# A fused conv and attention kernel: two casts move to ScalarE, the convolution chain is cut differently, and token shifts become matmuls

## The chip, the cores and the metric

The kernel runs on one core of one Trainium2 chip. The metric is the device time of one execution in microseconds; it is 363.76 us before the change (median of three runs, 363.28 to 363.76).

## The reference

The input is x, eight images of 16 x 16 tokens with 32 channels, in fp32. Five stages follow one another:

1. A deformable convolution: x is normalised and projected; a depthwise 3x3 convolution, a layer norm and a GELU give, for each token, 8 groups x 9 points of offsets and softmax weights. At each point the projected image is sampled bilinearly, weighted, summed over the points and projected again; x is added.
2. A convolution block with batch norms and hard swish: a 1x1 convolution, then twice (1x1, 3x3, residual sum), a concatenation with a second 1x1 branch, a leaky ReLU, a last 1x1 convolution:

```
trunk = hard_swish(bn(cv1(y)))
for m in 0, 1:
    trunk = trunk + hard_swish(bn(conv3x3(hard_swish(bn(conv1x1(trunk))))))
out = hard_swish(bn(cv4(leaky(bn([cv3(trunk), cv2p(y)])))))
```

3. A layer norm and a causal linear attention over the 256 tokens of an image.
4. A token norm, then a mixture of spectral filters: a long causal convolution along the tokens, with 32 x 32 matrices for each tap.
5. A token norm and a softmax attention, a token norm and a mixture of eight experts of which two are used, and the output.

## The kernel before, in words

Every engine has its own program, in an order that is written out by hand; semaphores tie them together (`wait_ge`, `then_inc`). The tensors lie either by channel (partition = 4 images x 32 channels, 512 columns = 2 x 256 tokens) or by token (partition = 128 tokens).

**Sampling (main loops of all engines, `chunks`).** An image has 9 x 256 = 2304 points, cut into four chunks of 512 and one of 256; eight images make 40 chunks q. VectorE's loop per chunk is two products (`times_tent_x`, L671), the residual of the image before (L678, once an image), `tent_y` of the chunk two ahead (mhat, L664), two more products. TensorE makes the four sums over rows (L1223), the sums over columns (L1235), replicates the points of the chunk two ahead in two steps (L1207, L1209), and turns the points of the next image (L1193). ScalarE reads the replicated points (`tent_parts`: above L996, two tents L1001) and rounds mhat (`high_part`, L1008); GpSimd ends the tents (L486) and computes the low part of mhat (L490).

**Units.** The point weights of image u ("unit u") are made while the image two before it is sampled. VectorE finds the largest logit at chunk 1 of that image (`best_logit`, `LOGIT_AT`), ScalarE takes the exponential (`exponent`), VectorE normalises at chunk 3 (`normalise`, `HIGH_AT`) and the values are then split into three bf16 parts: VectorE casts the high part (L714), GpSimd subtracts it (rest, L501), VectorE casts the middle part a chunk later (L719, `MID_AT`), GpSimd subtracts again (low part, L506). Units 0 and 1 are made ahead of the loop or at its start. On GpSimd, chunks 4, 7, 8 and 9 also carry a mixing of filter matrices (`MIX_AT`, L514) that TensorE's taps matmuls (L1300) wait for.

**Convolutions.** From L1318 on TensorE and VectorE take turns: `conv` (L1308) writes a PSUM bank, `hard_swish6` reads it in three steps (batch norm L732, relu L738, product L741), L748 adds the result to trunk, and the next `conv` waits for `conv_ready`. `keep_clock` (L1134) issues matmuls on a constant tile whose results nobody reads. GpSimd meanwhile clears hid_pad, val2, q_sel, u_hi and u_lo (L522 to L526), without waiting for anything but the last projection.

**Token shift and spectral filter.** `token_norm(0)` writes each normalised token four times side by side (tok_4, L831). TensorE transposes the 16 blocks of 128 tokens (L1407), so each of four groups of 32 partitions holds the channels of the same tokens. Group j of u_hi and u_lo must hold them 4 j tokens later: ScalarE and VectorE therefore read each group of 32 partitions by itself, at its own column (`shifted_half`): eight roundings to u_hi (L1087 on ScalarE, L843 on VectorE) and eight subtractions to u_lo (L851). Then the spectral matmuls run (L1430): for the first half of the tokens with u_hi, then with u_lo, and the same for the second half.

## Time and profile before

| what | value |
| --- | --- |
| median of three runs | 363.76 us |
| the profiled execution | 363.75 us |
| its span, first to last instruction | 361.6 us |
| mean granted TensorE clock | 0.981 |
| TensorE matmul busy | 329.0 us (91%) |
| TensorE weight load busy | 222.7 us (62%) |
| VectorE busy | 248.0 us (69%) |
| ScalarE busy | 169.9 us (47%) |
| GpSimd busy | 142.3 us (39%) |

The span is the time from the first to the last instruction on the core; the execution is longer by 2.15 us. Busy time is counted from an instruction's start to its end; matmuls overlap, and `keep_clock` counts as busy. In the rows PE is TensorE's matmuls, DVE is VectorE, ACT ScalarE and POOL GpSimd; L671 is line 671 of the kernel. A matmul in fp32 shows as two passes. In a timeline an entry in brackets is the idle time of the engine ahead of the row, with the instruction that ended it. "The chain of waits" is the chain of work that ended last, followed back from the last instruction to whatever released each step.

### The profile page before, as it was taken

What the parts mean: (1) busy time and instruction counts of PE and PEld (TensorE: products, weight loads), DVE (VectorE), ACT (ScalarE), POOL (GpSimd) and SP (SyncE); (2) the same over time, 40 slices, a digit from 0 to 9 for tenths busy, and PEclk for the clock granted to TensorE, in tenths of its full rate; (3) what the DMA queues carried; (4) which work ended last, traced back from release to release, by engine and by line L of the source; (5) the groups of instructions that cost most, each with busy time, mean ns of one, the idle gap of its engine ahead of it and who ended that gap; (6) DMA issues with size and microseconds to landing.
All of it is one profiled execution on the core that took longest, in us unless ns stands there. A gap on an engine that the chain in (4) does not pass through costs nothing.

```text
span 361.6 us, 6278 instructions
## 1 busy us (share of the span) xinstructions
PE 329.0 (91%) x2286; PEld 222.7 (62%) x2286; DVE 248.0 (69%) x488; ACT 169.9 (47%) x334; POOL 142.3 (39%) x176
## 2 busy tenths in 40 slices
PE   8998598999999899998998887979998999999886
PEld 7477344434444444434444347757997999889876
DVE  4579388879788798878866654363859923465586
ACT  2354746657577575656758520005027303394410
POOL 3507566977558384664969744000000000000000
PEclk9999679999999999999999998999999999999999
DMA  5530200000100004910000013000000000000000
GB/s 176 197 48 2 93 23 1 32 29 3 51 2 32 29 25 83 142 23 0 4 1 2 0 35 132 2 0 1 2 0 2 0 2 2 1 2 0 2 1 29
DMA packets 23711, 10.92 MB, mean 30 GB/s; under 512 B 20929, under 2 KB 21953, under 8 KB 23425
## 3 DMA queue, kind: packets, MB, share of 16 engines
q1 hardware_dynamic: 23681, 10.53, 12.5%
q8 instruction: 18, 0.29, 0.4%
q14 instruction: 12, 0.10, 0.1%
HBM read 8.03 MB, written 2.49 MB: 29 GB/s over the span
## 4 chain that ended last, share of the span: by engine, by line
PE 58%; DVE 23%; ACT 9%; issue 6%; POOL 2%; DMA 1%; DVEq 0%; SPq 0%; ACTq 0%
PE PS L1223 12%; PE PS L1235 8%; PE PS L1430 5%; PE PS L1207 5%; DVE prod L671 4%; PE PS L1134 3%; PE PS L1308 3%; DVE u_lo L851 3%; ACT rows L988 2%; PE PS L1156 2%; PE PS L1300 2%; DVE mhat L664 2%; PE PS L1251 2%; PE PS L1492 2%; PE PS L1529 1%
## 5 line engine op out<-in xcount | busy, mean ns | idle before, releaser
L671 DVE SCALAR_TENSOR_TENSOR prod<-tent_x,PS 128x512 f32<-128x512 f32 (+1 forms) x160 | 92.8, 626 | 2.8 <-PE PS L1223 1.0
L1001 ACT ACTIVATE tent_x<-PS 128x512 f32<-128x512 f32 (+1 forms) x80 | 44.4, 555 | 46.5 <-PE PS L1209 46.0
L486 POOL TENSOR_SCALAR tent_x<-tent_x 128x512 f32<-128x512 f32 (+1 forms) x80 | 45.8, 580 | 40.2 <-ACT tent_x L1001 38.4
L1223 PE MATMUL PS<-mhat_hi,img_hi 64*128 64x512 f32 (+1 forms) x160 | 53.5, 504 | 4.9 <-DVE prod L671 3.8
L1134 PE MATMUL PS<-idle 128*128 128x128 f32 x394 | 51.4, 286 | 1.0 <-POOL idle L457 1.0
L1134 PEld LDWEIGHTS PS<-idle 128*128 128x128 f32 x394 | 49.2, 201 | 3.8 <-issue 2.6
L490 POOL TENSOR_TENSOR mhat_lo<-mhat,mhat_hi 128x512 fp32r<-128x512 f32 (+1 forms) x40 | 47.9, 1197 | 5.2 <-ACT mhat_hi L1008 2.6
L664 DVE SCALAR_TENSOR_TENSOR mhat<-PS,above 128x512 f32<-128x512 f32 (+1 forms) x40 | 25.4, 636 | 27.3 <-PE PS L1209 26.2
L1223 PE MATMUL PS<-mhat_hi,img_lo 64*128 64x512 f32 (+1 forms) x160 | 41.1, 397 | 0.0
L1235 PE MATMUL PS<-prod,deform 128*32 128x512 f32 (+1 forms) x320 | 39.2, 562 | 0.1
L1223 PE MATMUL PS<-mhat_lo,img_hi 64*128 64x512 f32 (+1 forms) x160 | 38.1, 379 | 0.0
L1223 PEld LDWEIGHTS PS<-mhat_hi,img_hi 64*128 64x128 f32 x160 | 23.0, 191 | 24.5 <-DVE prod L671 13.5
L1207 PE MATMUL PS<-rows,tables 56*128 56x512 bf16 (+1 forms) x80 | 29.9, 373 | 8.7 <-ACT rows L988 3.6
L1207 PEld LDWEIGHTS PS<-rows,tables 56*128 56x128 bf16 x80 | 7.5, 94 | 45.4 <-issue 25.1
L1209 PE MATMUL PS<-rows,tables 34*128 34x512 bf16 (+1 forms) x80 | 30.1, 377 | 0.0
L1008 ACT ACTIVATE mhat_hi<-mhat 128x512 fp32r<-128x512 f32 (+1 forms) x40 | 23.6, 589 | 8.5 <-DVE mhat L664 5.2
L996 ACT ACTIVATE above<-PS 128x512 f32<-128x512 f32 (+1 forms) x40 | 22.0, 550 | 5.2 <-PE PS L1209 5.2
L1223 PEld LDWEIGHTS PS<-mhat_lo,img_hi 64*128 64x128 f32 x160 | 22.1, 192 | 2.6
L988 ACT ACTIVATE rows<-PS 98x1024 bf16<-98x1024 bf16 (+1 forms) x24 | 18.9, 793 | 5.0 <-PE PS L1193 5.0
L1223 PEld LDWEIGHTS PS<-mhat_hi,img_lo 64*128 64x128 f32 x160 | 19.9, 193 | 0.3
L1193 PE MATMUL PS<-ident,parts 128*98 128x128 bf16 x144 | 12.5, 224 | 2.9 <-DVE yA L678 2.7
L1091 ACT ACTIVATE spec_sum<-PS 32x256 f32<-32x256 f32 (+2 forms) x16 | 6.0, 377 | 18.6 <-PE PS L1430 18.3
(287 smaller groups left out, 546.6 us busy)
## 6 DMA issues: line engine op xcount, KB each, us to landing
taps<-taps_dram SPq DMA_DIRECT2D x16, 120.0 KB, 4.2
cblock<-cblock_dram SPq DMA_DIRECT2D x1, 1585.5 KB, 6.4
mix<-mix_dram SPq DMA_DIRECT2D x1, 1462.0 KB, 6.2
taps_dram<-taps_half SPq DMA_DIRECT2D x4, 256.0 KB, 2.1
taps_dram<-taps_half SPq DMA_DIRECT2D x4, 224.0 KB, 2.3
deform<-deform_dram SPq DMA_DIRECT2D x1, 788.5 KB, 6.8
img<-m_plus_dram SPq DMA_DIRECT2D x1, 512.0 KB
img<-m_minus_dram SPq DMA_DIRECT2D x1, 512.0 KB
```

The source lines that it names most:

```text
L486: nc.gpsimd.tensor_scalar(tent, tent, -1.0, 1.0, ALU.mult, ALU.add).then_inc(tent_ready, 1)
L490: nc.gpsimd.tensor_tensor(mhat_lo[:, q % NBUF, 0:w], mhat[:, q % 2, 0:w], mhat_hi[:, q % NBUF, 0:w].bitcast(F32), ALU.subtract).then_inc(m ...
L664: V.scalar_tensor_tensor(mhat[:, q % 2, 0:w], PS[:, REP_M, 0:w], 0.0, above[:, 0:w], ALU.max, ALU.min).then_inc(mhat_ready, 1)
L671: V.scalar_tensor_tensor(prod[:, q % 2, 2 * k + half, 0:w], tent_x[:, q % NBUF, half, 0:w], 0.0, PS[:, SUM + 2 * k + half, 0:w], ALU.max, ...
L988: A.activation(rows[:, b % 2, p0 * T:p1 * T], PS[0:LANES, tr_bank(b, i), :].bitcast(BF16)[:, 0:(p1 - p0) * T], ACT.Copy).then_inc(rows_rea ...
L1001: A.activation(tent_x[:, q % NBUF, half, 0:w], PS[:, REP_X, 0:w], ACT.Abs).then_inc(dist_x_ready, 1)
L1008: A.activation(mhat_hi[:, q % NBUF, 0:w], mhat[:, q % 2, 0:w], ACT.Copy).then_inc(mhat_hi_ready, 1)
L1134: M.matmul(PS[:, bank, 0:P], idle[:], idle[:], start=True, stop=True)
L1207: M.matmul(PS[:, REP_M, 0:w], s_(("above", "below")[second])[0:M_ROWS, :], rows[0:M_ROWS, b % 2, o:o + w], start=True, stop=True)
L1209: M.matmul(PS[:, REP_X, 0:w], s_(("x0", "x1")[second])[X_ROW:LANES, :], rows[X_ROW:LANES, b % 2, o:o + w], start=True, stop=True).then_inc ...
L1223: last = M.matmul(PS[:, SUM + 2 * k + half, 0:w], image[g, b, k, :], points[g, q % NBUF, 0:w], start=(i == 0), stop=(i == 2))
L1235: last = M.matmul(PS[c * C:(c + 1) * C, ACC, 0:w], d_("pick_g"), prod[:, q % 2, c, 0:w], start=(k == 0), stop=(k == NCH - 1))
```

## The change

**Casts.** For units 2 to 7 the high cast and the middle cast move from VectorE to ScalarE. Both stand between `tent_parts` and `high_part`: the high cast one chunk after `HIGH_AT`, the middle cast two chunks after it. GpSimd's two subtractions for these units come one chunk later than before, in the same place of a chunk. A new semaphore, weighted_ready, tells ScalarE that VectorE has normalised.

**Convolutions.** In the second block the 1x1 convolution is accumulated in PSUM from two matmuls, one of trunk and one of the block's result, so the sum into trunk is done beside it; the second sum is not made at all, as cv3 is taken of trunk and of the result in turn. In the last hard swish ScalarE computes a sixth of the batch norm's result while VectorE computes the relu; the multiplication by a sixth at the end goes. GpSimd clears q_sel after the second step of the chain and only the 32 columns of padding of u_hi and u_lo, after the fourth.

**Shift.** tok is written once (tok_n). A tile `shifter` holds 16 columns of zeros and the identity. One matmul takes the 32 columns of an image's tokens as weights and 128 columns of `shifter`, begun 4 j columns early, as the moving operand, and writes group j of the bank, shifted by 4 j tokens; for the second half of the tokens, three short matmuls more bring the last 4 j tokens of the first half in. All four groups then lie alike, and ScalarE and VectorE round and subtract whole banks of 128 x 512.

```diff
@@ gpsimd, chunk loop
-                if q - AHEAD in HIGH_AT:
-                    u = HIGH_AT[q - AHEAD]
+                if HIGH_AT.get(q - AHEAD) == 1 or HIGH_AT.get(q - AHEAD - 1, 0) > 1:
+                    u = HIGH_AT.get(q - AHEAD - 1) or 1
...
-                if q - AHEAD in MID_AT:
-                    u = MID_AT[q - AHEAD]
+                if MID_AT.get(q - AHEAD) == 1 or MID_AT.get(q - AHEAD - 1, 0) > 1:
+                    u = 1 if MID_AT.get(q - AHEAD) == 1 else MID_AT[q - AHEAD - 1]
@@ gpsimd, behind the loop
             nc.gpsimd.memset(hid_pad[:], 0.0).then_inc(hid_zero, 1)
+            nc.gpsimd.memset(shifter[:, 0:EDGE], 0.0).then_inc(shifter_ready, 1)
+            nc.gpsimd.tensor_copy(shifter[:, EDGE:EDGE + P], e_("ident")).then_inc(shifter_ready, 1)
+            pool.wait_ge(conv_ready, 2)
+            nc.gpsimd.memset(q_sel[:], 0.0).then_inc(q_zero, 1)
             nc.gpsimd.memset(val2[:, :, C:C + 1], 1.0).then_inc(ones2_set, 1)
-            nc.gpsimd.memset(q_sel[:], 0.0).then_inc(q_zero, 1)
+            pool.wait_ge(conv_ready, 5)
             for u in (u_hi, u_lo):
-                nc.gpsimd.memset(u[:].bitcast(F32), 0.0).then_inc(shift_zero, 1)
+                nc.gpsimd.memset(u[:, :, 0:PAD].bitcast(F32), 0.0).then_inc(shift_zero, 1)
@@ vector, chunk loop
                     normalise(u)
-                    V.tensor_copy(hi, src).then_inc(high_parts, 1)
-                if q in MID_AT:
-                    u = MID_AT[q]
+                    if u == 1:
+                        V.tensor_copy(hi, src).then_inc(high_parts, 1)
+                if MID_AT.get(q) == 1:
+                    u = 1
@@ vector, convolutions
-                step(hard_swish6(2 + 2 * m, hid[:, 0:T]))
-                V.tensor_tensor(trunk[:], trunk[:], hid[:, 0:T], ALU.add).then_inc(conv_ready, 1)
+                hard_swish6(2 + 2 * m, hid[:, 0:T]).then_inc(conv_ready, 1)
+                if m == 0:
+                    dve.wait_ge(conv_ready, 3)
+                    dve.wait_ge(trunk_read, 1)
+                    V.tensor_tensor(trunk[:], trunk[:], hid[:, 0:T], ALU.add).then_inc(conv_ready, 1)
...
-            step(hard_swish6(6, hid[:]))
-            V.tensor_scalar(tA[:], hid[:], 1.0 / 6.0, None, ALU.mult).then_inc(conv_ready, 1)
+            dve.wait_ge(conv_ps, 7)
+            V.tensor_scalar(lin[:], PS[:, 1, :], bn_s[:, 6:7], bn_b[:, 6:7], ALU.mult, ALU.add).then_inc(last_lin, 1)
+            dve.wait_ge(last_lin, 1)
+            V.tensor_scalar(relu3[:], lin[:], 3.0, 0.0, ALU.add, ALU.max).then_inc(last_lin, 1)
+            dve.wait_ge(last_lin, 2)
+            dve.wait_ge(sixth_ready, 1)
+            V.scalar_tensor_tensor(tA[:], relu3[:], 6.0, hid[:], ALU.min, ALU.mult).then_inc(conv_ready, 1)
@@ vector, shift
+            for i in range(2 * TH):
+                hi, lo, src = shifted(i)
+                dve.wait_ge(u_hi_ready, i + 1)
+                V.tensor_tensor(lo, src, hi.bitcast(F32), ALU.subtract).then_inc(u_lo_ready, 1)
@@ scalar, chunk loop, between tent_parts(q + AHEAD) and high_part(q + AHEAD)
+                    if HIGH_AT.get(q - 1, 0) > 1:
+                        u = HIGH_AT[q - 1]
+                        src, hi, mid, lo = points_of(u)
+                        act.wait_ge(weighted_ready, u - 1)
+                        A.activation(hi, src, ACT.Copy).then_inc(high_parts, 1)
+                    if HIGH_AT.get(q - 2, 0) > 1:
+                        u = HIGH_AT[q - 2]
+                        src, hi, mid, lo = points_of(u)
+                        act.wait_ge(rest_ready, u)
+                        A.activation(mid, left_of(u), ACT.Copy).then_inc(mid_parts, 1)
@@ scalar, last hard swish and shift
+            act.wait_ge(last_lin, 1)
+            A.activation(hid[:], lin[:], ACT.Copy, scale=1.0 / 6.0).then_inc(sixth_ready, 1)
...
+            for i in range(2 * TH):
+                hi, _, src = shifted(i)
+                act.wait_ge(shift_ps, i + 1)
+                A.activation(hi, src, ACT.Copy).then_inc(u_hi_ready, 1)
@@ tensor, convolutions (the second block, and cv3)
+            M.matmul(PS[:, 2, 0:T], c_("m1_cv1"), trunk[:], start=True, stop=False).then_inc(trunk_read, 1)
+            keep_clock(3)
+            pe.wait_ge(conv_ready, 3)
+            M.matmul(PS[:, 2, 0:T], c_("m1_cv1"), hid[:, 0:T], start=False, stop=True).then_inc(conv_ps, 1)
...
             M.matmul(PS[:, 2, :], c_("cv2p"), yA[:], start=True, stop=False)
-            keep_clock(1)
-            pe.wait_ge(conv_ready, 5)
             for b2, (_, cols) in enumerate(halves):
-                last = M.matmul(PS[:, 2, cols], c_("cv3")[:, b2 * P:(b2 + 1) * P], trunk[:], start=False, stop=(b2 == B2 - 1))
+                M.matmul(PS[:, 2, cols], c_("cv3")[:, b2 * P:(b2 + 1) * P], trunk[:], start=False, stop=False)
+            pe.wait_ge(conv_ready, 6)
+            for b2, (_, cols) in enumerate(halves):
+                last = M.matmul(PS[:, 2, cols], c_("cv3")[:, b2 * P:(b2 + 1) * P], hid[:, 0:T], start=False, stop=(b2 == B2 - 1))
@@ tensor, shift (the transposes and a keep_clock(8) behind them go)
+            def shift_tokens(i):
+                h, half = divmod(i, 2)
+                for b in range(half * BQ, (half + 1) * BQ):
+                    bq, b2 = divmod(b, B2)
+                    o = (b % BQ) * P
+                    for j in range(4):
+                        ch = slice(j * C, (j + 1) * C)
+                        last = M.matmul(PS[ch, i, o:o + P], tok_n[:, ((b2 * TH + h) * BQ + bq) * C:][:, 0:C],
+                                        shifter[:, EDGE - 4 * j:EDGE - 4 * j + P], start=True, stop=(h == 0 or j == 0))
+                    if h:
+                        for j in range(1, 4):
+                            ch = slice(j * C, (j + 1) * C)
+                            last = M.matmul(PS[ch, i, o:o + 4 * j], tok_n[:, (b2 * TH * BQ + bq) * C:][:, 0:C],
+                                            shifter[:, EDGE + P - 4 * j:EDGE + P], start=False, stop=True)
+                last.then_inc(shift_ps, 1)
```

## Rows read from the trace of the kernel before

**Rows 1.** Page, granted TensorE clock in 40 slices of 9.04 us, tenths of full speed.

```profile
PEclk9999679999999999999999998999999999999999
```

**Rows 2.** Chain of waits, one image; columns: start us, length us, engine, tile, line.

```profile
126.48 0.61 PE PS L1223 x5
...
139.24 1.00 PE PS L1235 x8
140.24 0.86 PE PS L1251 x4
```

**Rows 3.** Timeline of VectorE, unit 5; columns: start us, us, engine line op out<-in xcount [idle].

```profile
127.82 0.39 DVE L714 CAST parts<-mxy 128x432 bf16<-128x432 f32 x1
128.12 0.74 DVE L671 SCALAR_TENSOR_TENSOR prod<-tent_x,PS 128x256 f32<-128x256 f32 x2
...
130.05 0.70 DVE L719 CAST parts<-rest 128x432 bf16<-128x432 f32 x1
```

**Rows 4.** Timeline of TensorE, same image.

```profile
128.69 0.74 PE L1223 MATMUL PS<-mhat_hi,img_hi 64*128 64x512 f32 x2
```

**Rows 5.** Timeline of ScalarE, rounding of mhat after the casts of units 2 and 5.

```profile
64.86 0.63 ACT L1008 ACTIVATE mhat_hi<-mhat 128x512 fp32r<-128x512 f32 x1 [0.43 <-DVE mhat L664]
...
129.50 0.63 ACT L1008 ACTIVATE mhat_hi<-mhat 128x512 fp32r<-128x512 f32 x1 [0.45 <-DVE mhat L664]
```

**Rows 6.** Timeline of GpSimd and TensorE around the second mixing.

```profile
67.19 1.03 POOL L506 TENSOR_TENSOR parts<-rest,parts 128x432 bf16<-128x432 f32 x1
...
69.35 1.29 POOL L490 TENSOR_TENSOR mhat_lo<-mhat,mhat_hi 128x512 fp32r<-128x512 f32 x1
...
70.61 1.26 POOL L514 TENSOR_TENSOR ln_all<-img 128x512 f32<-128x512 f32 x1
...
71.92 1.12 PE L1300 MATMUL PS<-ln_all,w_phi 128*128 128x512 f32 x2 [0.28 <-POOL ln_all L514]
```

**Rows 7.** Timeline of the convolutions, all engines.

```profile
217.03 2.02 POOL L526 MEMSET u_hi<- 128x2304 f32 x1
217.05 2.15 DVE L738 TENSOR_SCALAR relu<-lin 128x256 f32<-128x256 f32 x1
...
219.71 0.71 PE L1308 MATMUL PS<-trunk,cblock 128*128 128x256 f32 x2 [1.86 <-DVE trunk L741]
...
221.11 0.29 DVE L738 TENSOR_SCALAR relu<-lin 128x256 f32<-128x256 f32 x1
...
227.10 0.54 DVE L732 TENSOR_SCALAR lin<-PS,bn_s,bn_b 128x256 f32<-128x256 f32 x1 [5.24 <-PE PS L1308]
...
228.47 0.42 DVE L748 TENSOR_TENSOR trunk<-trunk,hid 128x256 f32<-128x256 f32 x1
...
228.94 0.70 PE L1308 MATMUL PS<-trunk,cblock 128*128 128x256 f32 x2 [0.55 <-DVE trunk L748]
...
235.26 0.54 DVE L732 TENSOR_SCALAR lin<-PS,bn_s,bn_b 128x256 f32<-128x256 f32 x1 [4.25 <-PE PS L1308]
...
237.11 1.13 PE L1333 MATMUL PS<-trunk,cblock 128*128 128x256 f32 x4 [0.81 <-DVE trunk L748]
...
241.88 0.43 DVE L738 TENSOR_SCALAR relu<-lin 128x512 f32<-128x512 f32 x1
...
243.55 1.12 PE L1341 MATMUL PS<-tA,early 128*128 128x512 f32 x2 [0.54 <-DVE tA L752]
```

**Rows 8.** Timeline of the token shift and the spectral filter.

```profile
271.20 2.50 DVE L831 TENSOR_TENSOR tok<-tok_c,tok_r 128x512 f32<-128x512 f32 x4
...
276.65 0.51 PE L1430 MATMUL PS<-u_hi,taps_hi 128*128 128x288 f32 x2 [0.45 <-ACT u_hi L1087]
...
284.92 1.60 PE L1430 MATMUL PS<-u_hi,taps_hi 128*128 128x288 f32 x10 [0.29 <-DVE u_lo L851]
```

**Rows 9.** Chain of waits, second attention's values, columns as in group 2.

```profile
262.55 2.62 PE PS L1385 x24
```

**Rows 10.** Timeline of TensorE, transposes of one image's rows.

```profile
120.16 0.62 PE L1193 MATMUL PS<-ident,parts 128*98 128x128 bf16 x8 [0.45 <-DVE yA L678]
```

88 lines of the change are left out of this document (36 added, 52 removed).

## The prediction

> **What bounds the kernel now.** I read the granted clock first, then the chain of work that ended last, then the timelines of the engines in the three stretches that the change touches. The span is 361.6 us of an execution of 363.75 us; the median of the runs shown is 363.76 us, so a saving in the span is a saving in the time.
>
> The clock line [rows 1] has 40 slices of 9.04 us. It is 9 everywhere but in slices 4 and 5 (36 to 54 us) and in slice 24 (217 to 226 us). The last one is the start of the convolutions.
>
> Stretch one, sampling (46 to 215 us, 40 chunks, 21.5 us per image). In the chain of waits, one image after another looks alike: from 126.48 to 141.10 us every row of it belongs to TensorE, of which [rows 2] shows the first and the last two. Just before 126.48 VectorE was in the chain. So TensorE is the bound for most of an image and VectorE only at one place.
>
> Stretch two, the convolutions (215 to 244 us): a strict chain of matmul, three or four VectorE steps, matmul [rows 7]. Whatever leaves a step leaves the time.
>
> Stretch three, token shift and spectral filter (271 to 304 us). The chain names nine VectorE pieces of about 1.2 us, but that reading is deceptive: TensorE started the spectral matmuls at 276.65 while VectorE still wrote u_lo, and had to wait only 0.29 us for it at 284.92 [rows 8]. What ends this stretch is when TensorE may begin its 1430 matmuls.
>
> **Part one, the casts of units 2 to 7.** Each unit takes two VectorE instructions away: the high cast at 127.82, after which the next product starts at 128.12 (0.30 us), and the middle cast at 130.05 (0.70 us, 0.61 of VectorE's time) [rows 3]. Which of them is on the path?
> - High cast: TensorE's row at 128.69 [rows 4] needs the two products that VectorE began at 128.12 and took 0.74 us for; VectorE runs without a gap here, so it is late by the 0.30. I take 0.30 for each of units 3 to 7: 1.5 us.
> - Middle cast: the products behind it feed TensorE rows from 132 us on, in the stretch where the chain is TensorE's alone [rows 2]. I take nothing. If it were all on the path it would be 0.61 x 6 = 3.7 us.
> - ScalarE gets both. Its rounding of 512 columns takes 0.63 us and it had idled 0.45 us just before, for mhat [rows 5]. A cast of 432 columns lies between 0.45 and 0.63; the high cast fits into that idle time. The middle cast stands one chunk later, waits for GpSimd's rest and pushes the rounding behind it; that rounding is of a chunk that TensorE uses some 3 us later, so I take nothing. If it did push TensorE, up to 0.63 per unit. Behind it in ScalarE's queue are the next chunk's two tent reads, for which TensorE's second replicate waits: that is the place where the cover could be gone.
> - GpSimd does the two subtractions one chunk later each. The transposes that need the low parts come 8 us afterwards, so nothing is late there. The exception is unit 2: the low part (1.03 us at 67.19) moves from ahead of chunk 7's tents to just ahead of the mixing at 70.61, for which TensorE waited already (0.28 us at 71.92) [rows 6]. Low part, tents and subtraction of chunk 7 took 70.61 - 67.19 = 3.42 us, in whatever order. Ahead of them now stand chunk 6's subtraction (1.29, as at 69.35), which can't start before ScalarE's rounding of that chunk ends at 64.86 + 0.63 = 65.49 [rows 5], and the rest (a subtraction of the low part's shape, 1.03). 65.49 + 1.29 + 1.03 + 3.42 = 71.23: the mixing starts 0.62 us later. TensorE waits for it, so unit 2 costs 0.62 and gains nothing.
>
> Sum: -1.5 + 0.62 = -0.88 us. Ends: -1.5 - 3.7 = -5.2 and +0.62 + 6 x 0.63 = +4.4.
>
> **Part two, the convolutions** [rows 7].
> - GpSimd cleared u_hi from 217.03 for 2.02 us; VectorE's relu beside it took 2.15 us, while the same instruction at 221.11 took 0.29. TensorE idled 1.86 us for the result (row at 219.71). The two large clears go (only the 32 columns of padding stay), and q_sel is cleared during the first 3x3 convolution, when VectorE has nothing to do. The short copy into shifter stands where q_sel's clear stood, and is done before the relu. Gain 1.86; nothing is late next, as TensorE was free at 217.85.
> - The idle time is followed by the slice with the low clock [rows 1]. From the 1x1 convolution to VectorE's reading of the 3x3 took 227.10 - 219.71 = 7.39 us in the first block and 235.26 - 228.94 = 6.32 in the second, at full clock. Without the idle time I take the second for both: gain 1.07. If the clock falls all the same, 0.
> - The sum into trunk leaves the path in the first block: 228.94 - 228.47 = 0.47, gain 0.46.
> - In the second block TensorE has more to do while VectorE works: the 3x3 is out of the way at about 235.06, then come the two passes of cv2p and four of cv3 on trunk. At the rate of [rows 2] (0.86 us for four passes of 256 columns) that is 0.86 + 0.86: free at 236.78 in place of 237.11. Gain 0.33, not 0.46.
> - The last hard swish: from its relu at 241.88 to TensorE at 243.55 were 1.67 us in three VectorE steps. Two of them are one-input steps of 0.43; with 0.04 of handing over after each of the three that leaves 0.69 for the product. Now ScalarE's sixth (0.63 by [rows 5]) runs beside the relu, then comes the product: 0.63 + 0.69 and 0.10 of handing over, 1.42. Gain 0.25.
>
> Sum: -3.97 us. Ends: -2.6 (no clock, half of the small ones) and -4.3.
>
> **Part three, the shift by matmuls.** Removed are 16 transposes (32 passes), eight ScalarE and VectorE roundings and eight subtractions of 32 x 1024, and the fourfold write of tok. Added are, per half of the images, 16 matmuls for the first half of the tokens and 28 for the second: 88 matmuls, 176 passes of 32 weight columns. In a column group there are 48: 32 with 128 columns, 16 with 4 to 12 columns.
> - The four groups run beside each other: eight passes of 512 columns, two per group, took 1.00 us [rows 2], so 0.125 per 128 columns. In a single group four passes of 256 took 0.86 [rows 2], so 0.108. I take 0.108.
> - The short passes: a pass with 33 moving columns and 128 weight columns took 2.62 / 24 = 0.109 [rows 9]. Here there are 32 weight columns. If the weights set the pace it is a quarter, 0.027; I take 0.06.
> - 32 x 0.108 + 16 x 0.06 = 4.4 us. Ends: 3.9 (0.027) and 32 x 0.125 + 16 x 0.109 = 5.7.
> - Start: the four writes of tok_n have a quarter of the 512 columns that took 2.50 us in all from 271.20 [rows 8]; the first two are done at about 271.75. The spectral matmuls then begin at 271.75 + 4.4 + 0.05 = 276.2 in place of 276.65. The roundings and subtractions (four of each, all of 128 x 512) are behind by one bank and no longer last: the wait of 0.29 at 284.92 goes too.
>
> Sum: -0.45 - 0.29 = -0.74 us; ends -1.25 and +0.56. So nearly all of the VectorE work that the chain named here is worth little, because TensorE's own shifting takes its place.
>
> **Forecast.** 363.75 - 0.88 - 3.97 - 0.74 = 358.2 us.
>
> **The rivals.**
> 1. ScalarE takes VectorE's place: the middle cast waits for GpSimd and the tent reads behind it hold TensorE's replicate. For it: GpSimd's rest now starts one chunk later. Against: ScalarE idles before each rounding [rows 5]. Price: 0.63 - 0.30 = 0.33 per unit, six units, and 0.62 for the mixing: part one becomes +2.6 and the time 363.75 + 2.6 - 4.71 = 361.6.
> 2. VectorE was the bound in more places than the chain shows, and both casts are worth their full time: part one is -(0.91 x 6) + 0.62 = -4.8 and the time 354.2. For it: VectorE runs without a gap around the casts, and the images after the fourth have no taps matmuls on TensorE and are no shorter for it. Against: [rows 2]. Half of it, 356.6, is likelier.
> 3. The column groups don't run beside each other in passes this short. Then 176 x 0.109 = 19.2 us of shifting, the spectral matmuls start at 291.0, 14.35 later, and the time is 363.75 - 0.88 - 3.97 + 14.35 - 0.29 = 373.0: slower. It decides from 4.4 + 5.6 = 10.0 us of shifting, 57 ns a pass. Against: the eight passes in 1.00 us.
> 4. The passes cannot be handed to the array quickly enough. The densest row shown is eight transposes in 0.62 us with the latency of the last one in it [rows 10], at most 0.078 each: 13.7 us, start at 285.5, time 358.9 + 8.85 - 0.29 = 367.5. The row is a bound, as those passes of 128 columns are no shorter by their own work. The Trainium skill, TensorE: Matmul & The Clock Gate, section "Wait — 56ns, not 53.3ns?", says that with the hardware decoder off each matmul costs the sequencer some 62 ns, whatever its size; that would be an estimate of 176 x 62 = 10.9 us of shifting and 364.7 us here. The eight rows in 0.62 us, less their latency, speak for the quicker case, though no row shows 176 passes in a row.
>
> **How the numbers follow.** Forecast 0.68, with a range of its own from 356.3 to 360.5; rival 1 0.17; rival 2 0.07; rivals 3 and 4 0.04 each. The range goes to 355.6 below (rival 2 by more than half) and 361.8 above (rival 1), which leaves out rivals 3 and 4 and the ends of the rest. A difference under 0.2% (0.7 us) cannot be told from none. Faster are the forecast and rivals 1 and 2, 0.92; the rest is slower, but for the case of rival 4 near 57 ns a pass: 0.02 same, 0.06 slower.
>
> **What would show it.** Relu of the first hard swish at about 0.3 us and slice 24 of the clock at 9; the centring matmul 25.5 us after the end of sampling in place of 29.5; 1430's first matmul within 4 to 6 us of the first shift, without a wait for u_lo behind it; image periods 0.3 us shorter for images 2 to 6, and GpSimd's second mixing later by some 0.7 us with TensorE waiting for it. It is wrong if the image periods grow (rival 1), or if the shift takes more than 6 us.

## The result, and the profile after

The changed kernel took 359.72 us (median of four runs, 359.5 to 359.96) beside 363.52 us of the kernel before (363.05 to 363.76): a ratio of 0.9897 with an interval from 0.988 to 0.9914. The forecast was 358.2 us. Run again beside some of its variants it took 359.49 us (358.45 to 360.27, four runs) against 364.76 us, a ratio of 0.9858 (0.9838 to 0.9877); below that is "the second run". The two medians of the changed kernel differ by 0.23 us only; the second ratio is lower because the kernel before took 1.24 us more beside it. The profiled execution of the first took 359.5 us with a span of 357.7 us, that of the second 358.45 us with 356.6 us, which is the fastest of its four and 1.04 us under its median.

The table cuts the span at instructions that exist in all three traces. Each cell is the difference of two starts, in us; the last column is what the forecast's terms say for the row. The starts are those of VectorE's first tent product (38.22 us before, 38.18 after, 38.49 in the second run), of the first projection (75.58, 77.26, 76.48), of the sixth (183.25, 183.87, 183.10), of the first 1x1 matmul of the convolutions (215.67, 216.30, 215.50), of the centring matmul (243.55, 240.25, 239.46), of VectorE's denominators of the second attention (265.19, 261.89, 261.10), of the first spectral matmul (276.65, 273.23, 272.17), of the first mixing matmul (304.07, 300.15, 299.09) and of VectorE's first output step (357.91, 354.00, 352.96).

| stretch | before | after | second run | forecast for the difference |
|---|---|---|---|---|
| tent product to first projection | 37.36 | 39.08 | 37.99 | +0.62 |
| first to sixth projection (five images) | 107.67 | 106.61 | 106.62 | -1.50 |
| sixth projection to convolutions | 32.42 | 32.43 | 32.40 | 0 |
| convolutions to centring | 27.88 | 23.95 | 23.96 | -3.97 |
| centring to denominators | 21.64 | 21.64 | 21.64 | 0 |
| denominators to spectral filter | 11.46 | 11.34 | 11.07 | -0.45 |
| spectral filter to mixing | 27.42 | 26.92 | 26.92 | -0.29 |
| mixing to output | 53.84 | 53.85 | 53.87 | 0 |
| sum | 319.69 | 315.82 | 314.47 | -5.59 |

So the first profile gives back 3.87 us and the second 5.22 us, and 1.09 us of the difference between the two lies in one row: the way to the first projection. The program is the same; the clock is not. The granted clock in 40 slices, from the changed kernel's page, answers [rows 1]:

```profile
PEclk9999759999999999999999999999999999999999
```

Slice 24 is now 9: the low clock at the start of the convolutions has gone. But slice 5 is a 5 where it was a 7 before. Two stretches of the same table of windows (columns: stretch, length, busy us and instructions of TensorE, weight loads, VectorE, ScalarE, GpSimd, granted clock, DMA share, GB/s) show it, first in the changed kernel's first profile, then in the second:

```profile
45.00:49.00 4.00, 4.00 (x19) 2.41 (x16) 2.78 (x6) 2.68 (x5) 2.52 (x3) 0.50 0.15 55
49.00:53.00 4.00, 4.00 (x19) 1.21 (x17) 2.75 (x7) 0.69 (x2) 1.76 (x3) 0.50 0.00 0
```

```profile
45.00:49.00 4.00, 4.00 (x19) 2.28 (x17) 2.31 (x5) 2.71 (x6) 2.14 (x3) 0.50 0.22 89
49.00:53.00 4.00, 3.85 (x24) 1.56 (x22) 3.90 (x9) 1.92 (x4) 2.72 (x5) 0.98 0.01 2
```

Both are at the low level (0.50, 1.2 GHz) up to 49 us. In the first it stays there for the next 4 us, in the second it is back at 2.4 GHz. By the trace's record of the clock the low stretch ended at 49.61 us in the kernel before, at 53.24 in the first profile after and at 49.16 in the second. All four executions of the first had a mean granted clock of 0.980 or 0.981, those of the second 0.976 to 0.986.

**The convolutions**, timeline of the changed kernel (start us, length us, engine, line, operation, out<-in, count, and in brackets the idle time before and what ended it), to be read against [rows 7]:

```profile
217.68 0.29 DVE L749 TENSOR_SCALAR relu<-lin 128x256 f32<-128x256 f32 x1
...
218.49 0.70 PE L1329 MATMUL PS<-trunk,cblock 128*128 128x256 f32 x2
...
220.69 1.80 POOL L528 MEMSET q_sel<- 128x2048 f32 x1 [4.48 <-DVE hid_pad L752]
...
224.88 0.55 DVE L743 TENSOR_SCALAR lin<-PS,bn_s,bn_b 128x256 f32<-128x256 f32 x1 [4.25 <-PE PS L1329]
...
226.26 0.70 PE L1352 MATMUL PS<-hid,cblock 128*128 128x256 f32 x2 [0.33 <-DVE hid L752]
...
232.58 0.54 DVE L743 TENSOR_SCALAR lin<-PS,bn_s,bn_b 128x256 f32<-128x256 f32 x1 [4.25 <-PE PS L1329]
...
234.10 1.03 PE L1362 MATMUL PS<-hid,cblock 128*128 128x256 f32 x4
...
238.77 0.63 ACT L1076 ACTIVATE hid<-lin 128x512 f32<-128x512 f32 x1 [21.57 <-DVE lin L766]
238.77 0.43 DVE L768 TENSOR_SCALAR relu<-lin 128x512 f32<-128x512 f32 x1
...
240.25 1.12 PE L1370 MATMUL PS<-tA,early 128*128 128x512 f32 x2 [0.35 <-DVE tA L771]
```

The relu takes 0.29 us where it took 2.15, GpSimd's long clear lies under the first 3x3 convolution, and each link of the chain can be measured by two starts.

**The shift**, TensorE's timeline of the changed kernel, against [rows 8]:

```profile
268.55 2.23 PE L1436 MATMUL PS<-shifter,tok_n 128*32 128x128 f32 x73 [1.26 <-DVE tok_n L849]
...
272.50 0.20 PE L1441 MATMUL PS<-shifter,tok_n 128*32 128x12 f32 x1 [0.34 <-issue]
...
273.23 0.54 PE L1469 MATMUL PS<-u_hi,taps_hi 128*128 128x288 f32 x2
...
278.49 2.74 PE L1469 MATMUL PS<-u_lo,taps_hi 128*128 128x288 f32 x20
281.07 1.53 PE L1469 MATMUL PS<-u_hi,taps_hi 128*128 128x288 f32 x10
```

73 passes take 2.23 us, the row at 281.07 has no idle time ahead of it any more, and there is a pause of 0.34 us at 272.50 in which TensorE waited for nothing that the profile shows.

**The casts**, ScalarE's timeline of the changed kernel in the image of [rows 3 to 5]:

```profile
129.77 0.60 ACT L1011 ACTIVATE tent_x<-PS 128x512 f32<-128x512 f32 x1 [0.68 <-PE PS L1230]
130.26 0.56 ACT L1050 ACTIVATE parts<-mxy 128x432 bf16<-128x432 f32 x1
130.72 0.62 ACT L1018 ACTIVATE mhat_hi<-mhat 128x512 fp32r<-128x512 f32 x1
131.24 0.37 ACT L998 ACTIVATE rows<-PS 98x256 bf16<-98x256 bf16 x1
131.50 0.60 ACT L1006 ACTIVATE above<-PS 128x512 f32<-128x512 f32 x1
131.98 0.60 ACT L1011 ACTIVATE tent_x<-PS 128x512 f32<-128x512 f32 x1
```

The cast (L1050) fills the gap ahead of the rounding, but ScalarE then runs without a pause into the next chunk's tent. The gap of 0.68 us ahead of the second tent read is still open.

**The second mixing**, GpSimd's and TensorE's timeline of the changed kernel, against [rows 6]:

```profile
71.29 1.04 POOL L508 TENSOR_TENSOR parts<-rest,parts 128x432 bf16<-128x432 f32 x1
...
72.28 1.27 POOL L516 TENSOR_TENSOR ln_all<-img 128x512 f32<-128x512 f32 x1
...
73.61 1.13 PE L1321 MATMUL PS<-ln_all,w_phi 128*128 128x512 f32 x2 [1.10 <-POOL ln_all L516]
```

TensorE's wait there has grown from 0.28 to 1.10 us.

### The profile page after: what moved, and what is told of

Its sections match the earlier page's. It is cut to its first block, busy times and chain, and to the rows that moved or that the text cites. A ratio compares the mean times of both kernels' runs of the same rounds, so it can differ in the third digit from the quotient of the medians.

```text
span 357.7 us, 6557 instructions
## 1 busy us (share of the span) xinstructions
PE 327.6 (92%) x2428; PEld 221.3 (62%) x2428; DVE 230.7 (64%) x469; ACT 170.7 (48%) x344; POOL 138.9 (39%) x178
## 4 chain that ended last, share of the span: by engine, by line
PE 61%; DVE 18%; ACT 10%; issue 7%; POOL 2%; DMA 1%; DVEq 0%; SPq 0%; ACTq 0%; POOLq 0%
PE PS L1244 12%; PE PS L1256 9%; PE PS L1469 8%; PE PS L1228 5%; DVE prod L681 4%; PE PS L1155 3%; PE PS L1329 3%; ACT rows L998 2%; DVE mhat L674 2%; PE PS L1177 2%; PE PS L1321 2%; PE PS L1272 2%; PE PS L1531 2%; PE PS L1568 2%; PE PS L1414 1%
## 5 line engine op out<-in xcount | busy, mean ns | idle before, releaser
L1244 PE MATMUL PS<-mhat_hi,img_hi 64*128 64x512 f32 (+1 forms) x160 | 51.7, 509 | 4.5 <-DVE prod L681 3.5
L492 POOL TENSOR_TENSOR mhat_lo<-mhat,mhat_hi 128x512 fp32r<-128x512 f32 (+1 forms) x40 | 47.1, 1178 | 7.3 <-ACT mhat_hi L1018 4.7
L1155 PE MATMUL PS<-idle 128*128 128x128 f32 x370 | 47.5, 283 | 1.0 <-POOL idle L459 1.0
L1155 PEld LDWEIGHTS PS<-idle 128*128 128x128 f32 x370 | 45.4, 198 | 3.3 <-issue 2.1
L1256 PE MATMUL PS<-prod,deform 128*32 128x512 f32 (+1 forms) x320 | 40.1, 573 | 0.1
L1244 PE MATMUL PS<-mhat_hi,img_lo 64*128 64x512 f32 (+1 forms) x160 | 39.2, 399 | 0.0
L1244 PE MATMUL PS<-mhat_lo,img_hi 64*128 64x512 f32 (+1 forms) x160 | 36.5, 382 | 0.0
L1244 PEld LDWEIGHTS PS<-mhat_hi,img_hi 64*128 64x128 f32 x160 | 21.6, 192 | 22.9 <-DVE prod L681 13.1
L1244 PEld LDWEIGHTS PS<-mhat_lo,img_hi 64*128 64x128 f32 x160 | 20.8, 193 | 2.6
L871 DVE COPY spec_sum<-PS 32x256 f32<-32x256 f32 (+4 forms) x16 | 6.8, 426 | 16.8 <-PE PS L1469 16.5
```

The costliest lines, as they stand in the source:

```text
L492: nc.gpsimd.tensor_tensor(mhat_lo[:, q % NBUF, 0:w], mhat[:, q % 2, 0:w], mhat_hi[:, q % NBUF, 0:w].bitcast(F32), ALU.subtract).then_inc(m ...
L1155: M.matmul(PS[:, bank, 0:P], idle[:], idle[:], start=True, stop=True)
L1244: last = M.matmul(PS[:, SUM + 2 * k + half, 0:w], image[g, b, k, :], points[g, q % NBUF, 0:w], start=(i == 0), stop=(i == 2))
L1256: last = M.matmul(PS[c * C:(c + 1) * C, ACC, 0:w], d_("pick_g"), prod[:, q % 2, c, 0:w], start=(k == 0), stop=(k == NCH - 1))
```

## The experiments: each part by itself

The four kernels of this section are the kernel before with one piece of the change. They shared the runs of the kernel before: 364.00 us (362.53 to 365.76, 23 runs).

**Part one alone.** The casts of units 2 to 7, with GpSimd's share of them moved. (The expectation names unit 2 as staying on VectorE; in this kernel it moves too, as in the change, and its price is in the theory's sum.)

```diff
+                    if HIGH_AT.get(q - 1, 0) > 1:
+                        ...
+                        A.activation(hi, src, ACT.Copy).then_inc(high_parts, 1)
+                    if HIGH_AT.get(q - 2, 0) > 1:
+                        ...
+                        A.activation(mid, left_of(u), ACT.Copy).then_inc(mid_parts, 1)
```

> The kernel before with part one alone (the two casts of units 3 to 7 on ScalarE, unit 2's on VectorE with GpSimd's share moved). Theory (the parts add, and the time lost at the start of sampling is TensorE's clock): unit 2's second mixing costs +0.6 us, five images give back 0.21 each, -1.05, so -0.4 us if TensorE's clock rises as early as before (about 49.6 us into the span), and about +0.6 us if the rise comes late (53.2) with this part, as it did in the changed kernel. Rival (ScalarE takes VectorE's place): images as long as before, 21.6, so +0.6 with the early rise. Rival (both casts worth their full time): -4 us or more.

Measured: 363.78 us, ratio 0.9998 (0.9981 to 1.0015). In its trace the way to the first projection takes 37.97 us (+0.61 on 37.36), with the clock's rise at 49.97, and five images take 106.58 (-1.09 on 107.67): -0.48 us by the trace. The theory's sum is within the interval, which also holds none at all; the rival of longer images falls (21.22 to 21.37 us per image in place of 21.45 to 21.60), and so does the one of -4 us.

**Part two alone.** The convolution chain and the clears.

```diff
+            pool.wait_ge(conv_ready, 2)
             nc.gpsimd.memset(q_sel[:], 0.0).then_inc(q_zero, 1)
...
-                step(hard_swish6(2 + 2 * m, hid[:, 0:T]))
-                V.tensor_tensor(trunk[:], trunk[:], hid[:, 0:T], ALU.add).then_inc(conv_ready, 1)
+                hard_swish6(2 + 2 * m, hid[:, 0:T]).then_inc(conv_ready, 1)
```

> The kernel before with part two alone (the convolution chain and the later, shorter GpSimd clears). Theory: from the second convolution's first read to the next matrix -3.9 us, the low clock slice gone, nothing else moved: 359.7 us, ratio 0.989. Rival (the gains overlap with what part one or three does): under -3.0 us.

Measured: 361.77 us, ratio 0.9931 (0.991 to 0.9951). The stretch of the convolutions takes 23.96 us, -3.92, as the theory said. The median shows about half of it, 2.23 us, which would fit the rival's number; the stretch itself does not. In the profile, mixing to output took 57.09 us (300.22 to 357.31), 3.25 more than before: the clock was low from 303.10 to 309.93 us, at the end of the mixing and in the idle matmuls behind it, a stretch that is taken up below.

**Part three alone.** The shift by matmuls; GpSimd's clears stay as they were, behind the two short instructions that fill the shift matrix.

```diff
+            nc.gpsimd.memset(shifter[:, 0:EDGE], 0.0).then_inc(shifter_ready, 1)
+            nc.gpsimd.tensor_copy(shifter[:, EDGE:EDGE + P], e_("ident")).then_inc(shifter_ready, 1)
             nc.gpsimd.memset(val2[:, :, C:C + 1], 1.0).then_inc(ones2_set, 1)
             nc.gpsimd.memset(q_sel[:], 0.0).then_inc(q_zero, 1)
             for u in (u_hi, u_lo):
                 nc.gpsimd.memset(u[:].bitcast(F32), 0.0).then_inc(shift_zero, 1)
```

> The kernel before with part three alone (the shift by matmuls). Theory: spectral start -0.1, wait for the low part -0.5: -0.6 us, ratio 0.998. Rival (the gain shows only where the clears were moved too, since the shift's start hangs on them): 0. Rival (the passes are issued at 62 ns each): +3 us or more from the start of the shift to the spectral stage.

Measured: 369.04 us, ratio 1.0127 (1.0097 to 1.0157): slower, and not by any of the three ways expected. The shift itself did its work: denominators to spectral filter 11.13 us (-0.33), spectral filter to mixing 26.92 (-0.50). The loss is in the convolutions, 31.49 us (+3.61), and its place can be read in the timeline of this kernel, VectorE's relu between GpSimd's clears:

```profile
216.53 1.80 POOL L526 MEMSET q_sel<- 128x2048 f32 x1
...
218.02 4.38 DVE L740 TENSOR_SCALAR relu<-lin 128x256 f32<-128x256 f32 x1
218.28 2.02 POOL L528 MEMSET u_hi<- 128x2304 f32 x1
220.24 2.02 POOL L528 MEMSET u_lo<- 128x2304 f32 x1
222.44 0.43 DVE L743 SCALAR_TENSOR_TENSOR trunk<-relu,lin 128x256 f32<-128x256 f32 x1
222.92 1.22 PE L1300 MATMUL PS<-trunk,cblock 128*128 128x256 f32 x2 [4.09 <-DVE trunk L743]
```

The two short instructions push the clears back by 0.28 us against the first 1x1 convolution (q_sel's clear starts 0.11 us before it, in place of 0.39), so the relu now starts 0.32 us before the end of q_sel's clear and waits through the rest of it and both clears behind it: 4.38 us in place of the 2.15 of [rows 7], and TensorE idles 4.09 us. In the kernel before, the relu began just as q_sel's clear ended, and it got in between the other two, of which the second then took 2.16 us in place of 2.02:

```profile
218.99 2.16 POOL L526 MEMSET u_lo<- 128x2304 f32 x1
```

The other 1.4 us of the 3.61 come with the low clock behind the stall, which lasts from 222.30 to 229.13 here and from 220.27 to 223.69 in the kernel before. Of the rest of the +5.4 us of span, 1.63 is low clock behind the mixing (11.40 us from mixing to third attention in place of 9.77), and 0.98 lies ahead of the first projection. So the shift alone makes this kernel slower, by a wait that it doesn't cause but moves into a worse place, and only part two's delay of the clears makes it a gain. The three parts do not add.

**The clears alone.** GpSimd's clears later and shorter, the chain as before.

```diff
+            pool.wait_ge(conv_ready, 2)
             nc.gpsimd.memset(q_sel[:], 0.0).then_inc(q_zero, 1)
...
+            pool.wait_ge(conv_ready, 4)
             for u in (u_hi, u_lo):
-                nc.gpsimd.memset(u[:].bitcast(F32), 0.0).then_inc(shift_zero, 1)
+                nc.gpsimd.memset(u[:, :, 0:PAD + 16].bitcast(F32), 0.0).then_inc(shift_zero, 1)
```

> The kernel before with nothing changed but GpSimd's clears of the two shift buffers, later and shorter, so that they no longer run beside VectorE's relu. Theory: the relu's 1.86 us and the low clock slice behind it, 1.07, go: -2.9 us, ratio 0.992. Rival (the low clock slice has its cause in the other waits of the convolutions, not in the relu's stall): -1.9 us and a PEclk slice under 9 stays there. Rival (another read of VectorE takes the stall): 0.

Measured: 361.39 us, ratio 0.9931 (0.9909 to 0.9953); the convolutions take 25.04 us, -2.84, and the clock line has no dip there:

```profile
PEclk9999779999999999999999999999999999999999
```

The theory holds and both rivals fall: the stall of the relu was also the cause of the low clock behind it, and together they are 2.84 of the 3.92 us of part two. Of the fourteen profiles the three with the stall (the kernel before, parts one and three alone) have low clock behind it, and none of the eleven without. A clear that GpSimd does "beside" the chain was its dearest link.

## The experiments: variants of the changed kernel

The first four of these ran beside the kernel before at 364.76 us (363.36 to 365.26, 11 runs), the other four beside it at 364.77 us (363.25 to 365.27, 11 runs).

**The changed kernel again.** No edit.

> The changed kernel once more, for TensorE's low clock at the start of sampling: 10.2 us long in the profile of before, 6.8 to 10.2 in those of the three parts alone, 13.7 in that of the changed kernel. Theory (the clock's rise falls where it falls, whatever the change): here 6.8 to 10.2 us again, and the first projection 0.6 to 1.0 us after that of before, not 1.7; time 359.0 to 359.7 us. Rival (the change itself makes the low stretch longer): 13.7 us again, first projection 1.7 us late, 359.7 us.

Measured: 359.49 us, ratio 0.9858 (0.9838 to 0.9877). The low stretch is 10.2 us long and the first projection comes 0.63 us later against the first tent product (table above): the theory holds, as the same program had 13.7 and 10.2 us. The two profiles in which it was 13.7, the first of the changed kernel and one variant (end at 52.30), took 39.08 and 39.06 us to the first projection; this one, with the end at 49.16, took 37.99.

**Unit 2 back on VectorE.**

```diff
-                    if HIGH_AT.get(q - 1, 0) > 1:
+                    if HIGH_AT.get(q - 1, 0) > 2:
...
-                    if u == 1:
+                    if u <= 2:
                         V.tensor_copy(hi, src).then_inc(high_parts, 1)
```

> The changed kernel with the casts of unit 2 alone back on VectorE and GpSimd's share of it at its old place; units 3 to 7 stay on ScalarE. Theory (the wait for GpSimd's second mixing is unit 2's): the first projection comes 0.6 us earlier against the same clock, image periods stay at 21.28, 21.23, 21.37, 21.38, 21.36 with at most the first changed: -0.6 us on the changed kernel. Rival (the mixing is late for the order of GpSimd's other work): 0.

Measured: 359.79 us, ratio 0.9863 (0.9842 to 0.9884). By the trace the way to the first projection is 37.37 us, -0.62 on the second run of the changed kernel, and the five images take 106.51 (-0.11, of which 0.07 in the first). The mixing is again where [rows 6] had it:

```profile
70.84 1.26 POOL L516 TENSOR_TENSOR ln_all<-img 128x512 f32<-128x512 f32 x1
...
72.15 1.13 PE L1321 MATMUL PS<-ln_all,w_phi 128*128 128x512 f32 x2 [0.28 <-POOL ln_all L516]
```

So the theory holds in the trace. The median does not show the gain: mixing to third attention took 11.39 us here in place of 9.77, the low clock behind the mixing once more.

**The high cast between the two tent reads.**

```diff
                     A.activation(tent_x[:, q % NBUF, half, 0:w], PS[:, REP_X, 0:w], ACT.Abs).then_inc(dist_x_ready, 1)
+                    if half == 0 and HIGH_AT.get(q - AHEAD - 1, 0) > 1:
+                        u = HIGH_AT[q - AHEAD - 1]
+                        ...
+                        act.wait_ge(weighted_ready, u - 1)
+                        A.activation(hi, src, ACT.Copy).then_inc(high_parts, 1)
```

> The changed kernel with the high cast between ScalarE's two reads of the horizontal tent, where ScalarE waits 0.68 us, in place of behind the second. Theory (the 0.09 us missing of the 0.30 per image is the next tent, late behind the cast): images of 21.28 in place of 21.37, so -0.45 us over five. Rival (the missing 0.09 has its cause on TensorE or VectorE): periods unchanged, 0. Rival (the second tent is now late, since the cast waits for VectorE's last product of the normalising): +0.1 per image or more.

Measured: 360.13 us, ratio 0.9877 (0.9849 to 0.9904), with the low stretch at the start 13.7 us long in its profile. The image periods are 21.26, 21.14, 21.27, 21.29 and 21.27 us, against 21.28, 21.24, 21.35, 21.37 and 21.38 in the second run: -0.39 us, of which the first image has none and the others 0.08 to 0.11 each. ScalarE's timeline of this variant, same image as above:

```profile
128.41 0.59 ACT L1011 ACTIVATE tent_x<-PS 128x512 f32<-128x512 f32 x1
129.04 0.57 ACT L1016 ACTIVATE parts<-mxy 128x432 bf16<-128x432 f32 x1
129.67 0.60 ACT L1011 ACTIVATE tent_x<-PS 128x512 f32<-128x512 f32 x1
130.40 0.63 ACT L1023 ACTIVATE mhat_hi<-mhat 128x512 fp32r<-128x512 f32 x1
...
131.68 0.59 ACT L1011 ACTIVATE tent_x<-PS 128x512 f32<-128x512 f32 x1
```

From the second tent read to the next chunk's first it is now 131.68 - 129.67 = 2.01 us, against 131.98 - 129.77 = 2.21 in the changed kernel. The theory holds: with the cast in the other gap the image is 21.59 - 21.27 = 0.32 us shorter than before, the forecast's 0.30; behind the second tent it costs back a third of it.

**Idle matmuls in TensorE's gaps ahead of the loop.**

```diff
             transpose_rows(0, 0)
+            keep_clock(10, ACC)
             pe.wait_ge(mxy_ready, 4)
             replicate(0, 0)
+            keep_clock(10, ACC)
             replicate(0, 1)
...
                 replicate(q, 0)
+                pe.wait_ge(mxy_ready, len(MXY_ORDER))
+                keep_clock(10, SUM)
                 replicate(q, 1)
```

> The changed kernel with 30 more idle matmuls of 128 columns in three gaps of TensorE before the sampling loop (behind the first transposes, between the two replications of chunk 0, and between those of chunk 1). Theory (TensorE's clock falls at 39.6 us of the span because TensorE stood still for most of 34.9 to 40.7): the clock stays at 2.4 GHz there or falls later and for less, and the first projection comes 1 to 3 us earlier. Rival (the clock falls anyway, from the gaps of the first chunks at 42.5 to 43.6 and later): 0 to -0.5 us. Rival (the fillers run into the work behind them): up to +0.3 us.

Measured: 361.67 us, ratio 0.9925 (0.9908 to 0.9941): 2.2 us slower than the changed kernel beside it, which is the last rival's mechanism at several times its price. The fillings were made for gaps of 1.2 us with 0.11 us per idle matmul, which is the distance of two records; but each of these matmuls leaves two records, as TensorE's timeline of this variant shows:

```profile
34.90 2.45 PE L1155 MATMUL PS<-idle 128*128 128x128 f32 x20
37.28 0.39 PE L1228 MATMUL PS<-rows,tables 56*128 56x512 bf16 x1
```

Ten of them are 20 rows and 2.4 us, and the replication behind them came at 37.28 us in place of about 36.3. The first tent product came 1.98 us later than in the second run of the changed kernel (40.47 in place of 38.49). The theory on the clock is half right: it no longer fell at 39 us, but was low from 51.19 to 54.60. The way to the first projection was 39.15 us in place of 37.99; the third filling, behind which chunk 1's second replication starts 2.75 us after its first in place of 1.88, and the low clock on the products are both in that, and were not told apart.

What the low clock costs by itself shows between profiles that have the same code up to the first projection. With the clock low from 40.25 to 47.07 us (the kernel without the short passes, below) the way takes 37.78 us, from 38.92 to 49.16 (second run) 37.99, from 39.59 to 53.24 (first) 39.08. The first 3.4 us more cost 0.21 us, the next 1.09: the low clock costs by where it lies and not by its length alone.

**The middle cast back on VectorE**, behind the products of the chunk in which ScalarE made it.

```diff
-                if MID_AT.get(q) == 1:
-                    u = 1
+                if MID_AT.get(q) == 1 or MID_AT.get(q - 1, 0) > 1:
+                    u = MID_AT.get(q - 1) or 1
```

> The changed kernel with the middle cast of units 2 to 7 back on VectorE, behind the four products of the chunk in which ScalarE made it; the high cast stays on ScalarE. Theory (the high cast is the one on the path, the middle one is worth nothing): image periods stay at 21.35 to 21.38 within 0.05, 0 us. Rival (each cast on VectorE holds the products): periods of 21.6 again, +1 us over five images. Rival (the later middle cast makes the low part late for the transposes): up to +0.3 us per image.

Measured: 360.02 us, ratio 0.9869 (0.9838 to 0.9901). The image periods are 21.26, 21.26, 21.39, 21.41 and 21.42 us, together 0.12 us more than in the second run of the changed kernel. So the middle cast is worth about 0.03 us per image, and the high cast nearly all of what part one gives. To the first projection it took 38.60 us, with the low clock from 37.41 us on; how much of that is unit 2's later cast was not told apart. (In part three alone, with the casts as before, low clock from 37.98 us on went with 37.73 us, 0.37 more than before.)

**Without the short passes** of the shift.

```diff
-                    if h:
-                        for j in range(1, 4):
-                            ...
-                            last = M.matmul(PS[ch, i, o:o + 4 * j], ...
```

> The changed kernel without the 48 short passes of 4, 8 and 12 columns, so that the first tokens of the second half of each image lack their shifted neighbours. The forecast's term for them was 16 x 0.06 = 0.96 us. Theory (by the profile of the changed kernel, 0.28 us per image with and 0.22 without them): -0.5 us from the first pass to the spectral stage. Rival (the forecast's term): -0.96 us. Rival (62 ns for each of the 96 records): -6 us.

Measured: 357.93 us, ratio 0.9827 (0.9804 to 0.985). The shift is one row now, and the spectral filter starts 3.63 us after its first pass:

```profile
267.46 3.70 PE L1436 MATMUL PS<-shifter,tok_n 128*32 128x128 f32 x128 [1.26 <-DVE tok_n L849]
271.09 0.54 PE L1464 MATMUL PS<-u_hi,taps_hi 128*128 128x288 f32 x2
```

Where no pause interrupted the shift (the two kernels below) it took 4.12 us, so the short passes are worth 0.49 us, as by the theory, half of the forecast's term. The trace of the changed kernel has 48 rows of them (24 matmuls of two passes each), not the 96 of the expectation, so a row adds 10 ns; at 62 ns each they would be 3.0 us, and that rival falls too.

**Both mends.** Unit 2 on VectorE, and the high cast of units 3 to 7 between the two tent reads (the two edits above together).

> The changed kernel with both mends: unit 2 on VectorE, and the high cast of units 3 to 7 between ScalarE's two tent reads. Theory (they add): first projection 0.6 us earlier against the first tent product, five images of 21.27 or less, so -1.0 us on the changed kernel, 358.5 to 359 us where that has 359.5. Rival (the first mend's gain is lost again in the next image): -0.4 us.

Measured: 359.38 us, ratio 0.9858 (0.9833 to 0.9884). In the trace the mends are both there: 37.55 us to the first projection (-0.44 on the second run) and 106.04 us for the five images (-0.58), 1.02 us together, as the theory said. The time is that of the changed kernel, as mixing to output took 55.63 us in place of 53.87. TensorE's timeline of this kernel behind the mixing, and of the second run of the changed kernel:

```profile
298.13 3.65 PE L1480 MATMUL PS<-mix,spec_sum 128*128 128x32 f32 x32
301.62 6.79 PE L1155 MATMUL PS<-idle 128*128 128x128 f32 x44
308.24 0.60 PE L1488 MATMUL PS<-early,tok_n 128*128 128x128 f32 x4
```

```profile
299.09 3.65 PE L1480 MATMUL PS<-mix,spec_sum 128*128 128x32 f32 x32
302.58 5.16 PE L1155 MATMUL PS<-idle 128*128 128x128 f32 x44
307.57 0.60 PE L1488 MATMUL PS<-early,tok_n 128*128 128x128 f32 x4
```

The idle matmuls that are to keep the clock up are a fixed number. At the low clock they take 6.79 us in place of 5.16, and the transposes behind them wait for them and not for VectorE. What VectorE was doing shows in its own timeline of the kernel with both mends:

```profile
305.65 0.69 DVE L852 TENSOR_TENSOR tok_n<-tok_c,tok_r 128x512 f32<-128x512 f32 x1
```

It was done at 306.34, 1.9 us before the transposes began.

**Both mends and short fillings.** Fillings of 5, 5, 5 and 4 idle matmuls in the same gaps and in that of chunk 0.

```diff
+            keep_clock(5, ACC)
             pe.wait_ge(mxy_ready, 4)
...
                 rows_sum(q, 0)
+                if q == 0:
+                    keep_clock(4, SUM + 2)
```

> The kernel with both mends and 19 idle matmuls (5, 5, 5 and 4, at 0.22 us each, so that each filling is shorter than its gap) in four gaps of TensorE from the first transposes to chunk 0. Theory (filled without delay, the clock stays up through the first chunks or falls for one short stretch): the first projection 0 to 1 us earlier than with both mends alone, since the low clock cost little ahead of 49 us and 1.1 us behind it. Rival (the low stretch only comes later and lies on the products): 0 to +1 us.

Measured: 357.83 us (356.24 to 360.65, six runs), ratio 0.9827 (0.979 to 0.9863). The low stretch of the start is down to 47.97 to 51.38 us; to the first projection it takes 37.57 us, no less than with both mends alone, so the filling shortened the first chunks but put the rest of the low clock on the products. Of the kernels that compute all of the reference it has the lowest median, 1.7 us under the changed kernel of the other batch, but the two intervals overlap (0.979 to 0.9863 and 0.9838 to 0.9877): likely better, not shown. Its profile has no low clock behind the mixing; what its traces show for sure is the 1.0 us of the two mends.

## Why the prediction was right or wrong

The time, 359.72 us, lies between the forecast and the upper end of its own range. The direction of each part came as forecast, and the convolutions and unit 2 by the steps and at the price that were forecast; the gain of units 3 to 7 and the start of the filter were smaller, the wait for the low part was worth more, and a term for the clock was missing. Step by step:

1. **Convolutions, -3.97 forecast, -3.93 measured.** From the starts of [rows 7] and the timeline above: relu 2.19 us from the first 1x1 to the second in place of 4.04 (-1.85, forecast -1.86); 1x1 to the reading of the 3x3 6.39 us (-1.00, forecast -1.07); sum out of the first block 1.38 in place of 1.84 (-0.46, forecast -0.46); second block 1.52 in place of 1.85 (-0.33, forecast -0.33); last hard swish 1.48 in place of 1.67 (-0.19, forecast -0.25). The remaining 0.10 lies between the last two. The step that could have failed, that the clock's dip goes with the relu's stall, was shown by the clears alone.
2. **Unit 2, +0.62 forecast, +0.61 to +0.63 measured** in the two kernels whose clock rose as early as before, and -0.62 when undone. The addition of GpSimd's queue (subtraction, rest, low part, tents, subtraction, mixing) was right; counted from the first tent product the mixing started when forecast in the second run (71.50 us there is 71.23 here), and 1.09 us later in the first, at 72.28, with the longer low clock ahead of it.
3. **Units 3 to 7, -1.50 forecast, -1.06 measured.** The price of the high cast was right (0.32 per image where it is in the open gap), but the step "the high cast fits into that idle time" was not: the gap of 0.45 us ahead of the rounding was smaller than the cast's 0.56, as the forecast's own bounds of 0.45 to 0.63 for it said, and the cover, the next chunk's tent reads that the forecast named as the place where it could be gone, was gone by 0.1 us. That is rival 1's mechanism at a third of its price and by the high cast, where the rival had the middle one. And the first image gave 0.17 here and no more than 0.19 with the cast in the open gap. The middle cast at nothing was right within 0.03 per image. GpSimd's two subtractions were a chunk later in all of these kernels; what that alone is worth was not tried.
4. **Start of the spectral filter, -0.45 forecast, -0.12 and -0.39 measured.** The sum of the passes was too long and a term was missing. Without a pause the shift takes 4.12 us and not 4.4, and the stretch is 0.68 us shorter than before: the short passes are 0.49 and not 0.96, the long ones with the handing over 3.63 where the forecast had 32 x 0.108 = 3.46. But in six of the ten profiles with this shift TensorE paused towards its end, so that the same program took 4.68 us from the first pass to the filter in the first profile and 4.41 in the second. The pauses ("issue") have no releaser in the profile, and no run tested what makes them. The kept traces point at the loading of TensorE's code: the changed kernel's page counts, in a queue for instructions, 19 packets of 0.31 MB together,

```profile
q8 instruction: 19, 0.31, 0.3%
```

   and TensorE has 5056 instructions in that trace, some 260 to a packet. In all six profiles the pause stands at the same instruction of that count, also in part three alone, where the shift begins four instructions further on. The latest packet had landed 0.94 to 1.22 us before that instruction, and TensorE went on 1.31 to 1.48 us after the landing. In the kernel with both mends the packet had landed 1.45 us before, and in the two with fillings, where another part of the shift has that place, 6.7 and 8.8 us before, and none of these paused. That is an agreement of times; the cause stays open.
5. **Wait for the low part, -0.29 forecast, -0.50 measured.** The idle time of a row is counted from the modelled end of the matmul before it, and without a wait the next one starts ahead of that end: in the timeline of after, the row at 278.49 ends at 281.23 and the next begins at 281.07. The price of a wait is the difference of the starts with and without it, here about 0.29 + 0.16: that row began 8.27 us after the first spectral matmul in the kernel before, and 7.84 us after it in the changed kernel.
6. **TensorE's clock at the start of sampling, not in the sum, +1.09 in the first profile.** The same program ran with the long stretch and with one as short as before, so the change does not settle it; whether it makes the long one likelier is not shown. The range had room for it, but the text gave no term for it although [rows 1] showed the dip, so that the time fell inside is in part luck: by the profiles of one code there should have been a band of -0.2 to +1.1 here, and as much as +1.6 to +3.3 for the low clock behind the mixing, which five of the fourteen profiles have.

Rival 2 (both casts worth their full time) falls with part one alone, and rival 3 (column groups one after another) with 73 passes in 2.23 us, 31 ns a pass. For rival 4 the same row speaks: the Trainium skill, "TensorE: Matmul & The Clock Gate", section "Wait — 56ns, not 53.3ns?", gives some 62 ns per matmul where the hardware decoder is off, and no less than some 25 ns between starts in any case. The 176 passes would be 10.9 and 4.4 us by these, as estimates; the traces without a pause have them in 4.12 us, 23 ns each, and the 48 rows of the short ones add 0.49 us, 10 ns each, so that across column groups neither bound holds.

For the relu, the Trainium skill, "SBUF — State Buffer", section "Who interferes with whom", says that when VectorE runs an instruction in a two-port mode, of it and GpSimd the one that issues first holds the shared pair of ports for that whole instruction, while the other stands still. [Rows 7] agrees (0.29 us became 2.15 under a clear of 2.02), but a measured 4.38 us goes beyond it: the relu waited through the rest of one clear and two more that GpSimd issued back to back. That the clears are the cause is shown by the run in which they alone were moved; that the ports are the way is the page's account, which no run here tests.

## What to carry to other kernels

An instruction on an idle engine has a price by where it lies: read the queue of the engine that takes a step over and put the step into the gap that is longer than it, and read what that engine's long clears overlap on the engine beside it, as a shift of 0.28 us there decided over 2.2 us. Take each term from starts, not from idle times, and write a term for whatever the clock line shows at less than full, even where the change is elsewhere. A part of a change that is a loss by itself can be a gain with its neighbour, so try both the part and the whole.

## What the runs showed of the hardware that was not expected

- VectorE's relu of 256 columns waited through a row of GpSimd's memsets, 4.38 us for 0.29 us of work: in part three alone GpSimd's instructions back to back didn't let it in between. In the kernel before, and in part one alone, they did after one clear (2.15 us). What decides between the two stays open.
- TensorE's clock fell without any pause of TensorE: in the kernel with both mends the table of windows has it busy throughout, and yet at a mean of 0.60 in the last of these stretches (columns as above):

```profile
295.00:298.00 3.00, 3.00 (x27) 3.00 (x26) 1.46 (x4) 1.28 (x4) 0.00 (x0) 1.00 0.03 8
298.00:301.00 3.00, 3.00 (x30) 3.00 (x28) 0.81 (x2) 0.74 (x2) 0.00 (x0) 1.00 0.00 0
301.00:305.00 4.00, 4.00 (x23) 4.00 (x23) 2.89 (x6) 0.80 (x3) 0.00 (x0) 0.60 0.00 0
```

  What it did before it fell were the 32 mixing matmuls of 32 columns, the same as in the second run of the changed kernel, where the clock stayed at 1.00. What decides between the two stays open; it cost 1.6 us where it happened, by way of the idle matmuls, and 3.3 us in part two alone, where it lasted 6.8 us in place of 3.4.
- Passes of 4 to 12 columns cost some 10 ns a row where they are spread over three column groups: 0.49 us for 48 rows. The forecast had 0.06 us for each of 16 per group, 0.96 us.
